# A two-layer graph network on one core: sums cut into pieces around the next products, and a fourth tile per octet that is not gathered

## The chip, the cores and the metric

One core of a Trainium2 chip. The metric is the device time of one execution in microseconds. Engines: TensorE (PE), VectorE (DVE), ScalarE (ACT), GpSimd (POOL), SyncE (SP).

## The reference, cut to what matters

200000 edges, sorted by their target `dst`, join 12500 nodes of 128 features. Two layers, all in float32:

```python
h = relu(layernorm(x))                                   # layer 0
msg = h[src] * (edge_attr_6 @ W_rbf.T)
agg = zeros.at[dst].add(msg)
x = x + silu(agg @ W1.T + b1) @ W2.T + b2
h = relu(layernorm(x))                                   # layer 1
msg = silu(concat(h[src], h[dst], edge_attr_16) @ M1 + mb1) @ M2 + mb2
agg = segment_sum(msg, dst)
x = x + h + silu(concat(h, agg) @ M3 + mb3) @ M4 + mb4
```

## The kernel before

The edges are cut into 196 chunks of 1024: 8 tiles (K) of 128 edges, one edge per partition. Eight chunks are an octet; a loop body handles one octet p, its chunks being the steps s = 0 to 7. Layer 0 gathers rows of `h_table`, layer 1 rows of `a_table` (h times the part of M1 for the source). For each chunk g:

- SyncE (`load_chunk`) waits until chunk g-4 is summed and loads the node numbers `idst` and the edge features. `gath`, the ring of messages, has four slots (RING).
- GpSimd (`gather_group`, L626) gathers one tile of 128 rows per indirect DMA.
- TensorE (`products`) multiplies the edge features with their weights into `ps_pre`; in layer 1 the same matmul holds a one-hot for the target's part, which TensorE turned before (`turn`, L1294) and ScalarE copied (`copy_turned`).
- VectorE (`mix`, L1092) multiplies (layer 1: adds) gathered rows and products, builds the one-hot of the next chunk (`build_onehot`, L1073) and adds the finished window of the chunk before to `acc` (`add_window`, L1126). In layer 1 ScalarE applies silu (`silu_messages`, L875).
- TensorE sums the eight tiles of messages by one-hot matmuls (`sum_messages`, L1350; in layer 1 also the degrees, L1355). ScalarE copies the sums (`copy_sums`), and TensorE multiplies them with the layer's weights (`project`, L1365 or L1367 and L1368), which add_window then adds.

TensorE's order in a step, written out by hand, is: project(g-1), in layer 1 turn(g+1), all sums of g, products(g+1). VectorE's is: mix(g), build_onehot(g+1), add_window(g-1), column fills. The matmuls of products need `ps_pre` free, that is mix(g) done.

Three tiles of 64 per octet are not gathered, from octet 3 on in layer 0 and from octet 1 on in layer 1 (FIRST_FILLED). All node features lie turned in SBUF (features on partitions, a column per node); SyncE loads a tile's 128 node numbers (`load_numbers`), ScalarE or VectorE loads them into registers in lots of 16 and copies column after column into `columns_act0`, `columns_act1`, `columns_dve0` (`fill_columns`, L773 and L1115). In layer 0 TensorE transposes such a tile back (L1334) and VectorE copies and mixes it (L1090, L1101); in layer 1 TensorE multiplies it into `ps_pre` (L1330). COLUMN_TILES says which chunk takes which tiles, ACT_FILLS and DVE_FILLS which step fills which columns.

Beside this the node blocks run, one per octet, at fixed steps: in layer 0 silu_block (s = 2), the block product with W2 (3), take_x2 (4), normalise2, turn_h and copy_ht (5), times_w1 and times_w3 (6), keep_c and the stores (7); in layer 1 silu_block (2), the block product (3), the residual (4).

## Time and profile before

| | |
|---|---|
| time, median of 3 runs | 3831.04 us (3827.08 to 3834.67) |
| profiled execution | 3832.11 us, span 3830.3 us |
| TensorE busy | 2826.9 us (74%) |
| VectorE busy | 1966.4 us (51%) |
| ScalarE busy | 1902.2 us (50%) |
| GpSimd busy | 2832.2 us (74%) |
| DMA | 286.02 MB, mean 75 GB/s |

Busy is the union of the times in which an engine executes; register loads, branches and semaphore instructions are not counted, so GpSimd can be without a pause at 74%. Layer 0 lies in about the first 1900 us of the span, layer 1 behind it. In the rows below a line of the order of time gives the start of an instruction (or of several alike), its duration, engine, line and tiles, and in brackets how long the engine was idle before it and what released it.

### The profile page before, as it was taken

The numbers are of one execution on the slowest core, as the hardware profiler recorded it, in microseconds if no ns is written. First come the engines' busy times: TensorE is split into PE (matmuls) and PEld (weight loads), VectorE is DVE, ScalarE is ACT, GpSimd is POOL, SyncE is SP. The second block draws the span as 40 slices with busy tenths as digits, with TensorE's granted clock in tenths as the row PEclk, the third lists the DMA queues.
The fourth block names the chain that finished last, engine by engine and source line by source line (L and its number), as shares of the span: only waits on it lengthen the run. The fifth ranks groups of instructions, "written<-read, shape, count | busy, mean of one in ns | idle before, by whom it ended". The sixth has DMA issues, their size and how long they took to land.

```text
span 3830.3 us, 94059 instructions
## 1 busy us (share of the span) xinstructions
PE 2826.9 (74%) x18180; PEld 2525.9 (66%) x18180; DVE 1966.4 (51%) x8392; ACT 1902.2 (50%) x12716; POOL 2832.2 (74%) x3011
## 2 busy tenths in 40 slices
PE   2877787778777867787757777777777777777777
PEld 2776676667676766676656666666666666666666
DVE  7435555555555555555424454445444544454444
ACT  7324444443444344434325566556555655565554
POOL 7677777777777777777657777777777777777775
PEclk9865666565656566666678888888888888888888
DMA  7222223222322232223222222222222222232222
GB/s 206 50 73 71 68 68 76 71 68 68 76 71 68 68 79 68 68 70 77 67 66 68 75 76 72 73 76 75 72 73 76 75 72 74 74 77 72 74 75 62
DMA packets 290704, 286.02 MB, mean 75 GB/s; under 512 B 137115, under 2 KB 235429, under 8 KB 288825
## 3 DMA queue, kind: packets, MB, share of 16 engines
q0 software_dynamic: 95872, 196.34, 20.2%
q1 hardware_dynamic: 179503, 65.68, 7.2%
q10 hardware_dynamic: 14765, 19.20, 1.8%
q14 instruction: 542, 4.44, 0.4%
q8 instruction: 22, 0.36, 0.0%
HBM read 248.89 MB, written 32.06 MB: 73 GB/s over the span
## 4 chain that ended last, share of the span: by engine, by line
POOL 38%; issue 22%; PE 22%; ACT 9%; DVE 5%; ACTq 2%; DMA 1%; DVEq 1%; POOLq 0%; SPq 0%
POOL gath L626 38%; PE psum L1350 11%; ACT columns_act L773 5%; PE psum L1327 4%; PE psum L1355 2%; DVE onehot L1073 2%; ACT gath L875 2%; PE psum L1294 1%; ACTq L769 1%; ACT node_rows_buf L701 1%; PE psum L1323 1%; DVE gath L1092 1%; DVE rel L1067 1%; DMA node_rows_buf<-in_x 0%; ACT deg L722 0%
## 5 line engine op out<-in xcount | busy, mean ns | idle before, releaser
L626 POOL DMA_INDIRECT gath<-a_table,idst x1495 | 1410.8, 944 | 494.4 <-issue 452.2
L626 POOL DMA_INDIRECT gath<-h_table,idst x1437 | 1358.5, 945 | 455.3 <-issue 436.8
L1350 PE MATMUL psum<-onehot,gath 128*128 128x112 f32 x6192 | 1173.0, 368 | 519.3 <-DVE gath L1092 411.7
L1350 PEld LDWEIGHTS psum<-onehot,gath 128*128 128x128 f32 x6192 | 1099.4, 275 | 562.4 <-DVE gath L1092 387.0
L1092 DVE TENSOR_TENSOR gath<-gath,psum 128x1024 f32<-128x1024 f32 (+2 forms) x388 | 454.7, 1172 | 1030.0 <-PE psum L1327 517.1
L773 ACT COPY columns_act<-early_rows 128x1 f32 x5376 | 537.5, 187 | 334.1 <-issue 333.9
L773 ACT COPY columns_act<-node_rows_buf 128x1 f32 x5888 | 587.8, 187 | 225.9 <-issue 223.0
L1323 PE MATMUL psum<-w_rbf_s,feats 6*128 6x128 f32 x3064 | 463.0, 361 | 6.0 <-ACT columns_act L773 4.3
L1115 DVE COPY columns_dve<-node_rows_buf 128x1 f32 x2944 | 347.1, 154 | 210.8 <-issue 210.8
L1073 DVE TENSOR_TENSOR onehot<-rel,psum 128x896 f32<-128x896 f32 x392 | 425.4, 1085 | 38.5 <-issue 22.6
L1323 PEld LDWEIGHTS psum<-w_rbf_s,feats 6*128 6x128 f32 x3064 | 416.7, 256 | 38.6 <-issue 31.6
L1294 PE MATMUL psum<-ident_h,onehot 128*112 128x128 bf16 x1564 | 134.5, 234 | 411.4 <-DVE onehot L1073 407.6
L1327 PE MATMUL psum<-win_b,early_rows 128*128 128x128 f32 x3128 | 425.6, 290 | 1.1 <-ACT early_rows L870 1.1
L1115 DVE COPY columns_dve<-early_rows 128x1 f32 x2688 | 315.3, 154 | 200.6 <-issue 200.6
L1327 PEld LDWEIGHTS psum<-win_b,early_rows 128*128 128x128 f32 x3128 | 386.2, 200 | 28.6 <-issue 14.7
L723 ACT COPY sums<-psum 128x112 f32<-128x112 f32 x392 | 95.6, 244 | 621.1 <-PE psum L1350 620.6
L1294 PEld LDWEIGHTS psum<-ident_h,onehot 128*112 128x112 bf16 x1564 | 111.0, 141 | 441.8 <-issue 441.7
L875 ACT ACTIVATE gath<-gath 128x1024 f32<-128x1024 f32 x196 | 205.9, 1051 | 216.5 <-DVE gath L1092 136.0
L870 ACT CAST early_rows<-psum 112x1024 f32<-112x1024 bf16 x196 | 196.1, 1000 | 116.7 <-PE psum L1294 110.3
L722 ACT COPY deg<-psum 1x112 f32<-1x112 f32 x196 | 47.3, 241 | 270.7 <-PE psum L1355 268.3
L1126 DVE TENSOR_TENSOR acc<-acc,psum 128x112 f32 x392 | 104.8, 267 | 134.3 <-PE psum L1365 121.0
L1355 PE MATMUL psum<-onehot,ones_h 128*1 128x112 bf16 x1564 | 139.6, 246 | 0.0
(151 smaller groups left out, 1998.1 us busy)
## 6 DMA issues: line engine op xcount, KB each, us to landing
gath<-a_table,idst POOLq DMA_INDIRECT x1495
gath<-h_table,idst POOLq DMA_INDIRECT x1437
early_rows<-in_ef SPq DMA_DIRECT2D x195, 64.0 KB
win_b<-b_table SPq DMA_DIRECT2D x196, 56.0 KB
feats<-in_rbf SPq DMA_DIRECT2D x382, 12.0 KB
idst<-in_ids SPq DMA_DIRECT2D x382, 8.0 KB
node_rows_buf<-in_x ACTq DMA_DIRECT2D x5, 1120.0 KB
h_table<-node_rows_buf ACTq DMA_DIRECT2D x5, 1120.0 KB
```

Of the source, the lines that this page charges most:

```text
L626: pool.indirect_dma_start(out=gath[0:rows, r, t, :], out_offset=None, in_=table, in_offset=bass.IndirectOffsetOnAxis(ap=idst[0:rows, r, t: ...
L773: last = nc.scalar.copy(columns[name][:, a + e:a + e + 1], by_node[:, bass.ds(node, 1)])
L870: nc.scalar.copy(lhs[0:WINDOW, r, 0:k * rows], ps_oht[0:WINDOW, 0:k * rows]).then_inc(turned_copied, 1)
L875: nc.scalar.activation(gath[0:rows, r, 0:k, :], gath[0:rows, r, 0:k, :], ACT.Silu).then_inc(messages_ready, 1)
L1073: nc.vector.tensor_tensor(onehot[0:rows, r % 2, 0:k, :], rel[0:rows, r % 2, 0:k].unsqueeze(2).broadcast_to([rows, k, WINDOW]), iota[0:rows ...
L1092: last = nc.vector.tensor_tensor(gv, gv, pre[0:rows, 0:n, :], ALU.add if layer else ALU.mult)
L1115: last = nc.vector.tensor_copy(columns[name][:, a + e:a + e + 1], by_node[:, bass.ds(node, 1)])
L1294: last = nc.tensor.transpose(ps_oht[0:WINDOW, t * rows:(t + 1) * rows], oh[:, t, 1:2 * WINDOW:2], ident_h[0:rows, 0:rows])
L1323: last = nc.tensor.matmul(into[0:rows, t, :], tile[row, a * rows:(a + 1) * rows], w_rbf_s[row, :], start=True, stop=True)
L1327: last = nc.tensor.matmul(ps_pre[0:rows, t, :], lhs[:, r, t * rows:(t + 1) * rows], win_b[:, r, :], start=True, stop=n < 0)
L1350: last = nc.tensor.matmul(ps_sum, messages[:, t, :], onehot[0:rows, r % 2, t, :], start=(t == 0), stop=(t == k - 1))
L1355: last = nc.tensor.matmul(ps_deg, ones_h[0:rows, :], oh[:, t, 1:2 * WINDOW:2], start=(t == 0), stop=(t == k - 1))
```

## The change

- *A fourth tile per octet*, "half", at chunk 2 (layer 0) or chunk 6 (layer 1). Its columns 64 to 127 are filled from SBUF as before, by ScalarE in layer 0 (steps 5 to 7) and by VectorE in layer 1 (32 columns each in steps 0 and 4). Its rows 0 to 63 are fetched by SyncE: 16 registers are loaded, and one DMA per row goes from the table to the new tile `sync_rows`, 16 rows in each of four steps (SYNC_STEPS). VectorE mixes the upper rows out of `sync_rows` and the lower ones out of the turned columns.
- *The sums in pieces.* TensorE's step is now: sums of tiles 0 to 3 of g (layer 1: 0 to 2), in layer 1 turn(g+1), project(g-1), in layer 1 the sums of tiles 3 and 4, products(g+1), the rest of the sums (and the degrees). In layer 1 sums and degrees alternate between two banks of PSUM, and the wait for the copy of the sums falls away there.
- *ScalarE in layer 1* copies the sums of g-1 behind the silu of g, and then the turned one-hot; its fills lie behind both, 32 columns in each of the eight steps, act0 for the octet that follows.
- *Smaller*: load_block of the first x_block of layer 1 moves behind the first chunk loads, the bias matmul of the block product no longer waits for its input, the warm Silu stands ahead of the last copy of layer 0, and in the last group part 7 moves from r = 3 to r = 2.

The core of the diff:

```diff
-COLUMN_TILES = ({4: ("act0",), 6: ("act1", "dve0")}, {4: ("act0",), 7: ("act1", "dve0")})
+COLUMN_TILES = ({2: ("half",), 4: ("act0",), 6: ("act1", "dve0")}, {2: ("act0",), 6: ("half",), 7: ("act1", "dve0")})
 ACT_FILLS = ({0: (("act0", 0, 48),), 1: (("act0", 48, 96),), 2: (("act0", 96, 128), ("act1", 0, 16)),
-              3: (("act1", 16, 64),), 4: (("act1", 64, 128),)},
-             {0: (("act0", 0, 48),), 1: (("act0", 48, 96),), 2: (("act0", 96, 128),),
-              3: (("act1", 0, 48),), 4: (("act1", 48, 96),), 5: (("act1", 96, 128),)})
+              3: (("act1", 16, 64),), 4: (("act1", 64, 128),), 5: (("half", 64, 80),),
+              6: (("half", 80, 112),), 7: (("half", 112, 128),)},
+             {0: (("act1", 0, 32),), 1: (("act1", 32, 64),), 2: (("act1", 64, 96),), 3: (("act1", 96, 128),),
+              4: (("act0", 0, 32),), 5: (("act0", 32, 64),), 6: (("act0", 64, 96),), 7: (("act0", 96, 128),)})
 DVE_FILLS = ({0: ("dve0", 0, 32), 1: ("dve0", 32, 64), 2: ("dve0", 64, 96), 3: ("dve0", 96, 112),
               4: ("dve0", 112, 128)},
-             {1: ("dve0", 0, 32), 2: ("dve0", 32, 64), 3: ("dve0", 64, 96), 4: ("dve0", 96, 112),
-              5: ("dve0", 112, 128)})
+             {0: ("half", 64, 96), 1: ("dve0", 0, 32), 2: ("dve0", 32, 64), 3: ("dve0", 64, 96), 4: ("half", 96, 128),
+              5: ("dve0", 96, 128)})
+SUMMED_AHEAD0 = (4, 4)
+SUMMED_AHEAD1 = (3, 5)
+SYNC_STEPS = ((0, 1, 2, 3), (2, 3, 4, 5))
...
+            def fetch_rows(layer, q, p, n):
+                sp.wait_ge(numbers_loaded[layer]["half"], ...)
+                lo = n * LOT
+                _, nodes_of = nc.values_load_multi_w_load_instructions(
+                    numbers["half"][0:1, lo:lo + LOT], engines=(mybir.EngineType.SP,), min_val=0, max_val=N_NODES - 1,
...
+                for e, node in enumerate(nodes_of):
+                    sp.dma_start(sync_rows[lo + e:lo + e + 1, :], table[bass.ds(node, 1), :]
+                                 ).then_inc(sync_rows_landed[layer], 16)
...
-            def step(q, i, r, fills=()):
+            def step(q, i, r, fills=(), first=False):
                 silu_messages(q, i, r)
+                if not first:
+                    copy_sums(1, g - 1, r + 1)
                 if following(i, r):
                     copy_turned(q, *following(i, r))
-                for name, first, end in fills:
-                    fill_columns(1, q, i[0], name, first, first + LOT)
-                copy_sums(1, g)
-                for name, first, end in fills:
-                    fill_columns(1, q, i[0], name, first + LOT, end)
+                for name, lo, end in fills:
+                    fill_columns(1, q, i[0] if isinstance(i, tuple) else 0, name, lo, end)
...
+                if names == ("half",):
+                    dve.wait_ge(sync_rows_landed[layer], 16 * HALF * octet_count(layer, q, i[0]))
+                    last = nc.vector.tensor_tensor(gath[0:HALF, r, n, :], sync_rows[:, :], ps_pre[0:HALF, n, :],
+                                                   ALU.add if layer else ALU.mult)
...
                 def step(q, i, r, first=False):
+                    k = shape_of(i, r)[0]
+                    cuts = (SUMMED_AHEAD1 if layer else SUMMED_AHEAD0) if following(i, r) else (k // 2, k // 2)
+                    sum_messages(layer, q, i, r, 0, cuts[0])
+                    if layer and following(i, r):
+                        turn(q, *following(i, r))
                     if not first:
                         project(layer, q * N_CHUNKS + RING * number(i) + r - 1)
-                    if layer and following(i, r):
-                        turn(q, *following(i, r))
-                    sum_messages(layer, q, i, r)
+                    if cuts[1] > cuts[0]:
+                        sum_messages(layer, q, i, r, *cuts)
                     if following(i, r):
                         products(layer, q, *following(i, r))
+                    sum_messages(layer, q, i, r, cuts[1], k)
```

## Rows read from the trace of the kernel before

**Rows 1.** The profile page, part 4, the chain that ended last, shares by engine.

```profile
...
POOL 38%; issue 22%; PE 22%; ACT 9%; DVE 5%; ACTq 2%; DMA 1%; DVEq 1%; POOLq 0%; SPq 0%
...
```

**Rows 2.** Waits of GpSimd (POOL): us in total, times, longest us.

```profile
...
POOL gath L626 <- issue: 889.0, 2917, 0.3
POOL gath L626 <- DMA idst<-in_ids: 60.7, 15, 39.1
...
```

**Rows 3.** Busy time: an octet of each layer, then two groups of sums.

```profile
core 0: us, PE busy (x) PEld busy (x) DVE busy (x) ACT busy (x) POOL busy (x), PEclk, DMA share, GB/s
...
845.00:921.40 76.40, 57.95 (x305) 52.42 (x304) 43.49 (x191) 34.66 (x282) 57.80 (x62) 0.59 0.29 71
2403.30:2479.50 76.20, 55.81 (x432) 50.10 (x432) 37.84 (x165) 44.76 (x290) 57.60 (x61) 0.87 0.29 74
...
2434.70:2436.70 2.00, 2.00 (x18) 1.89 (x19) 1.45 (x13) 1.96 (x15) 1.70 (x2) 1.00 0.25 66
2462.30:2466.00 3.70, 3.70 (x18) 3.50 (x19) 1.32 (x12) 2.19 (x17) 2.79 (x4) 0.50 0.21 55
...
```

**Rows 4.** Waits, whole span: VectorE for the gathers of layer 0.

```profile
...
DVE gath L1092 <- DMA gath<-h_table,idst: 118.3, 39, 8.2
...
DVE gath L1090 <- DMA gath<-h_table,idst: 48.5, 18, 3.1
...
```

**Rows 5.** Order of time, VectorE, layer 1: start us, us, engine, line, tiles, idle.

```profile
...
2430.71 1.22 DVE L1092 TENSOR_TENSOR gath<-gath,psum 128x1024 f32<-128x1024 f32 x1 [2.77 <-PE psum L1327]
...
2433.11 0.26 DVE L1126 TENSOR_TENSOR acc<-acc,psum 128x112 f32 x1
...
2439.30 1.22 DVE L1092 TENSOR_TENSOR gath<-gath,psum 128x1024 f32<-128x1024 f32 x1 [0.18 <-PE psum L1327]
...
2451.53 0.27 DVE L1126 TENSOR_TENSOR acc<-acc,psum 128x112 f32 x1 [0.20 <-PE psum L1368]
...
```

**Rows 6.** Order of time, ScalarE (ACT), layer 1: the silu of a chunk's messages.

```profile
...
2433.49 1.05 ACT L875 ACTIVATE gath<-gath 128x1024 f32<-128x1024 f32 x1
...
```

**Rows 7.** Order of time, TensorE (PE), layer 1.

```profile
...
2433.34 0.63 PE L1294 MATMUL psum<-ident_h,onehot 128*112 128x128 bf16 x8 [2.06 <-DVE onehot L1073]
2434.69 2.01 PE L1350 MATMUL psum<-onehot,gath 128*128 128x112 f32 x16 [0.71 <-ACT gath L875]
...
2450.62 0.37 PE L1367 MATMUL psum<-sums,m_s 128*128 128x112 f32 x2
...
2460.47 1.07 PE L1294 MATMUL psum<-ident_h,onehot 128*112 128x128 bf16 x8 [2.26 <-DVE onehot L1073]
2462.26 3.72 PE L1350 MATMUL psum<-onehot,gath 128*128 128x112 f32 x16 [0.72 <-ACT gath L875]
...
2466.71 2.05 PE L1327 MATMUL psum<-win_b,early_rows 128*128 128x128 f32 x16
...
```

**Rows 8.** Order of time, VectorE, layer 0.

```profile
...
895.11 1.22 DVE L1092 TENSOR_TENSOR gath<-gath,psum 128x1024 f32<-128x1024 f32 x1
...
897.62 0.26 DVE L1126 TENSOR_TENSOR acc<-acc,psum 128x112 f32 x1
...
904.07 1.22 DVE L1092 TENSOR_TENSOR gath<-gath,psum 128x1024 f32<-128x1024 f32 x1
...
```

**Rows 9.** Order of time, TensorE, layer 0.

```profile
...
862.01 3.06 PE L1323 MATMUL psum<-w_rbf_s,feats 6*128 6x128 f32 x16
...
865.48 1.04 PE L1395 MATMUL psum<-ident,h_block 125*128 125x125 f32 x4
...
896.38 3.69 PE L1350 MATMUL psum<-onehot,gath 128*128 128x112 f32 x16 [4.96 <-DVE gath L1092]
...
```

**Rows 10.** Order of time, ScalarE, layer 0: the normalising of a block.

```profile
...
862.25 1.65 ACT L741 ACTIVATE h_block<-x_block,nmr,rstd 125x128 f32<-125x128 f32 x4
...
```

**Rows 11.** Order of time, SyncE's DMA issues, layer 1.

```profile
...
2416.33 0.36 SPq L494 DMA_DIRECT2D idst<-in_ids  x1
2416.89 0.32 SPq L500 DMA_DIRECT2D early_rows<-in_ef  x1
...
```

More of the change, by code:

```diff
@@ L212, in gnn_kernel, with ps_sum, ps_deg @@
         ps_oht = psum[:, 2, :].bitcast(BF16)
-        ps_sum = psum[:, 3, 0:WINDOW]
-        ps_deg = psum[0:1, 3, 256:256 + WINDOW]
+        def ps_sum(layer, r):
+            return psum[:, 5 if layer and r % 2 else 3, 0:WINDOW]
+        def ps_deg(r):
+            return psum[0:1, 5 if r % 2 else 3, 256:256 + WINDOW]
         ps_proj = psum[:, 4, 0:WINDOW]
@@ L574, in load_octet @@
                                     load_next(p - 1)
+                    if layer:
+                        sp.wait_ge(a_stored, done(32 * BLOCKS))
+                    else:
+                        sp.wait_ge(h_stored, H_STORES)
                     for s in range(OCTET):
@@ L762, in fill_columns @@
             def fill_columns(layer, q, p, name, first, end):
-                if first == 0:
-                    act.wait_ge(numbers_loaded[layer][name], 16 * octet_count(layer, q, p))
+                if first == (HALF if name == "half" else 0):
+                    act.wait_ge(numbers_loaded[layer][name], 16 * fills_so_far(layer, name, q, p))
                     act.sem_inc(waited["act"], 1)
@@ L837, in octet @@
                                     block_part0(8, p - 1)
-                        if not isinstance(p, int):
-                            for fill in ACT_FILLS[0].get(s, ()):
+                        for fill in ACT_FILLS[0].get(s, ()):
+                            if not isinstance(p, int) or (ahead(0, fill[0]) and p == FIRST_FILLED[0] - 1):
                                 fill_columns(0, q, p, *fill)
@@ L891, in _ @@
                 for s in range(OCTET):
-                    step(q, s // RING, s % RING)
+                    step(q, s // RING, s % RING, [f for f in ACT_FILLS[1].get(s, ()) if ahead(1, f[0])], first=(s == 0))
                 with act.Fori(1, OCTETS) as p:
@@ L1106, in fill_columns @@
                 by_node = h2_t if layer else h_t
-                if first == 0:
-                    dve.wait_ge(numbers_loaded[layer][name], 16 * octet_count(layer, q, p))
+                if first == (HALF if name == "half" else 0):
+                    dve.wait_ge(numbers_loaded[layer][name], 16 * fills_so_far(layer, name, q, p))
                     dve.sem_inc(waited["dve"], 1)
@@ L1276, in _ @@
         def _(pe):
-            pe.wait_ge(consts_ready, 5)
+            pe.wait_ge(consts_ready, 6)
             pe.wait_ge(ident_ready, 2)
@@ L1317, in products @@
                 for name in by_column:
-                    pe.wait_ge(columns_ready[layer][name], done(octet_count(layer, q, i[0])))
+                    if ahead(layer, name):
+                        pe.wait_ge(columns_ready[layer][name], fills_so_far(layer, name, q, i[0]))
+                    else:
+                        pe.wait_ge(columns_ready[layer][name], done(octet_count(layer, q, i[0])))
                 for t in range(k):
```

138 lines of the change are left out of this document (86 added, 52 removed).

## The prediction

> **What bounds the kernel now.** I read the chain that ended last first, then GpSimd's waits, then the busy time of one whole octet (8 chunks) in each layer, and last the order of time of the engines inside an octet. The chain puts 38% of the span on the gathers and 22% on "issue" [rows 1]; the two belong together, because "issue" is mostly the pause between one gather and the next. GpSimd pauses 2917 times for 0.3 us, 889.0 us in all, and waits for nothing else but 60.7 us on node numbers [rows 2]. So it is never free: an octet of 61 gathers takes 76.4 us in layer 0 and 76.2 us in layer 1, 57.8 and 57.6 us of it busy [rows 3], which is 1.25 us per gather. The rest is close behind. In layer 1 no row of that octet shows room: a step (one chunk) costs VectorE 8.6 us where it fills 32 columns [rows 5], and eight steps have to fit in 76.2. In layer 0 VectorE waits 118.3 + 48.5 us for gathers [rows 4], over 23 octets about 7 us each at most, since a wait for several things is put down to the last; I count 5.3 us of real room.
>
> One more thing is read here, TensorE's clock. Eight tiles of sums take 2.01 us where 1.00 of the clock is granted and 3.72 us where 0.50 is (2.4 and 1.2 GHz) [rows 3, 7]. In layer 0 the sums come after an idle time of up to 5 us and take 3.69 us [rows 9]; in layer 1 the idle times are about 2 us and the slow and the fast sums take turns [rows 7].
>
> **What the change removes.** One gather of 61 per octet, in 21 octets of layer 0 and 23 of layer 1: 44 x 1.25 = 55 us, if the gathers go on setting the pace. The new pace would be 60 x 1.25 = 75 us per octet. The x_block load that is moved behind the first chunk loads, and the Silu table load moved ahead of the last copy, are worth 0 to 5 us at the seam of the layers; I take 3.
>
> **What it adds to VectorE, and this decides.** Its program per step stays as it was: mix(g), one-hot(g+1), add_window(g-1), column fills, mix(g+1). add_window waits for TensorE's project(g-1). Before, project(g-1) stood first in TensorE's step, before the wait for mix(g), and was done by the time that VectorE asked. Now it stands behind the first piece of the sums of chunk g, and so behind mix(g) itself. Queued behind the waiting add_window are the fills and, behind these, the next mix, for which everybody waits.
>
> *Layer 1.* Before, add_window starts 2.40 us after the mix (2430.71 to 2433.11), and the next mix comes 6.19 us after it, with two lots of 16 columns between (2439.30) [rows 5]. Now, from the start of the mix: it takes 1.22 us [rows 5]; ScalarE's silu takes 1.05 [rows 6], with 0.2 us of handing over this is 2.47. Then come three of eight tiles of sums, 0.75 us fast or 1.40 slow; the turn of the one-hot, about 0.5 of its 0.63 fast, as the next group overlaps it, or 1.07 slow; and the projection, of which add_window starts 0.91 us after its start (2450.62 to 2451.53), slow by estimate 1.3 [rows 5, 7]. The sum is 4.6 us fast, 6.2 us slow, where there were 2.4. With 6.19 behind it a two-lot step lasts 10.8 or 12.4 us. Before there were three such steps and two with one lot; the fourth tile brings four lots more, so that six of eight steps (0 to 5) have two. I take the clock half and half, as rows 7 show it: 11.6. The octet: steps 0, 1, 2, 3 and 5: 58.0; step 4 with the block product ahead of its sums and the residual on VectorE, 12.8 (1.2 more, an estimate); steps 6 and 7 have no fill and are bound by TensorE: 2.47, the three tiles, turn, projection 0.8, two more tiles 0.5, products 2.05 [rows 7], which is 7.1 us fast and 9.3 slow. With the mixing of the column tiles (0.4) and ScalarE's two lots, which now also stand there and hold up the next silu by nearly 1 us, I take 8.5 each. Together 87.8 us instead of 76.2: +11.6 x 23 = 267 us. With the clock always fast it is 81.5 (+122 us), always slow 94.5 (+421 us).
>
> *Layer 0.* There is no silu, so the delay is smaller. Before, add_window comes 2.51 us after the mix (895.11 to 897.62) and the next mix 6.45 us after it [rows 8]. Now: mix 1.27, half of the sums 1.85 (half of 3.69 [rows 9]), projection 0.6 (between the 0.37 of [rows 7] and its double), handing over 0.1: 3.8 us, slow; 2.7 fast. That is +1.3 for each of steps 1, 2 and 3. Step 2 also mixes the half tile in three small operations: +0.8 (three operations on a tile, less an eighth of the mix; an estimate). In step 4 the block product stands ahead of the projection as before, and now the tail of chunk 3's sums and the first half of chunk 4's as well: +3.7 slow, +1.95 fast, I take 2.9. Step 5 on TensorE: its turn_h used to follow the products at once, with ScalarE's normalising hidden under them. Now the tail of the sums stands between, and ScalarE copies the sums only after it; so the copy (0.3, an estimate), normalising 1.65 [rows 10] and 0.15 of handing over lie open ahead of turn_h's 1.04 [rows 9]: +2.1. Steps 0 and 5 gain 0.3 each, because TensorE has only half of the sums left ahead of the products (3.06 us slow [rows 9]). The sum is 1.3 x 3 + 0.8 + 2.9 + 2.1 - 0.6 = 9.1 us. Of it 5.3 goes into the room that the gathers left: +3.8 x 21 = 80 us. With the clock always fast the additions are about 4.7 us and the octet ends at 75.5 to 76, -13 us.
>
> *ScalarE* gets 64 columns more in layer 0 (four lots, each 16 copies and their register loads, about 2.5 us as an estimate), in steps 5 to 7, where it waited for sums; hidden, at worst 2.5 us once per octet. In layer 1 it keeps 256 columns, now even over the steps; the copy of the sums no longer waits behind a lot, which is a gain that the sum above already holds. *The second bank* for the sums of layer 1 takes TensorE's wait for their copy away; it was short, 0 to 0.5 us.
>
> *SyncE* gets 64 one-row DMAs per octet, 16 in each of four steps. No one-row DMA with a register address stands in the trace. The nearest rows are its load of idst, 0.36 us and 0.56 us to the next issue, and the next, 0.32 [rows 11]. So 16 rows cost from 5.1 us (issue alone) to 9 us, plus about 1 us of register loads: I take 10, by the pitch of 0.56. With the chunk's own loads a step is 11.3 to 12.1 us, four times per octet, and the others 1.3 to 2.1. The node numbers for the gathers queue behind these rows and come up to 10 us later, but they are issued two chunks ahead. At the longer steps forecast that is hidden.
>
> **How the clock rule stands to this.** The rows show fast and slow sums taking turns after idle times of 2 us, and slow ones after 5 us. The Trainium skill, "TensorE: Matmul & The Clock Gate", section "HAM oscillation — how this bites in real kernels", says that bursts of matmuls divided by waits begin at the low clock every time. By it alone every step that leaves TensorE idle for long would begin slow, which is rival 4; the rows of layer 1 bear it out by half.
>
> **The sum.** The profiled execution took 3832.1 us (span 3830.3), 1.1 us over the median of 3831.0. 3832 + 267 + 80 - 3 = 4176 us.
>
> **Rivals.** (1) *The same mechanism with TensorE fast throughout*: +122 - 13 - 3, so 3938 us. For it: products in layer 1 are nearly always fast. Against it: the idle times get longer. (2) *The gathers stay the bound*, and the change does what it takes away: 3832 - 55 - 3 = 3774 us. For it, GpSimd has no room at all today. It needs six two-lot steps within (75 - 17 - 1.2) / 6 = 9.5 us, so add_window at 3.3 us after the mix in layer 1; mix, silu and hand-over alone take 2.47, so sums and projection would have to cost next to nothing. Or VectorE's register loads would have to run during its wait, which rows 5 and 8 don't show. (3) *SyncE's rows come late in layer 0*: mix(2) waits for the last of 64. Four steps of 1.3 + 1.0 + 16 t us and some 4.4 us of wait and landing have to fit in the 51 us from mix(5) to mix(2) of my steps; at t = 0.56 it takes 49, so it decides from t = 0.6. At 0.7 it is 7 us late, 147 us in 21 octets: 4323 us. (4) *Every first piece is slow*, because the new steps leave TensorE idle for 4 to 5 us, as those of layer 0 do today: 94.5 us per octet in layer 1, 3832 + 421 + 80 - 3 = 4330 us. The half of layer 1's sums that are fast come after shorter idle times, so its rows don't exclude it. (5) *It evens out* within 0.2%: the gathers gain 26 us in layer 0 and layer 1 loses that.
>
> **How the numbers follow.** Forecast 0.40; rival 1 0.20; rival 2 0.14; rival 3 0.12; rival 4 0.10; rival 5 0.04. A measurement of this kernel can tell about 0.2% (8 us) from no change. Slower 0.82, same 0.04, faster 0.14. The range goes from 3880 (below rival 1) to 4340 (above rivals 3 and 4); it leaves out rival 2 and little else. The likeliest time is 4176 us.
>
> **What would show it.** The steps are right if VectorE's line for acc shows a large wait for the projection (2 us a step, some 400 to 700 us in all, against little today), if GpSimd begins to wait for node numbers, if an octet lasts near 88 us in layer 1 and 80 in layer 0, and if turn_h waits for normalising. SyncE's row pitch is seen directly. I am wrong if GpSimd's waits stay at "issue" alone, if an octet of layer 1 lasts 75 us, or if VectorE's next mix comes under 9.5 us after the last one in steps with two lots.

## The result, and the profile after

The changed kernel takes 4552.8 us (median of 4 runs, 4544.4 to 4553.7), beside 3832.9 for the kernel before on the same chip: a ratio of 1.187 [1.185, 1.190]. It is 720 us slower. The forecast of 4176 us had the direction and the main wait right, and is 377 us short. The time lies outside the range as well, 213 us above its upper end. One of the four runs of g1 below, 3995 us, was in a slower state of the chip and is left out of its time.

The page of the changed kernel, the lines that answer to the small table of before and to [rows 1]: busy time by engine, the granted clock of TensorE in 40 slices, the queue that loads instructions, the chain that ended last.

```profile
span 4550.8 us, 109638 instructions
...
PE 3253.2 (71%) x18247; PEld 2941.3 (65%) x18247; DVE 2185.6 (48%) x9973; ACT 2073.0 (46%) x14253; POOL 2787.8 (61%) x2968
...
PEclk9865555555555555555777677777767677676777
...
q14 instruction: 799, 6.55, 0.5%
...
PE 38%; issue 19%; DVE 16%; ACT 12%; DVEq 9%; POOL 3%; ACTq 2%; DMA 1%; SPq 0%; POOLq 0%
```

The gathers have left the chain (38% to 3%). TensorE, VectorE and ScalarE share it now, which is how a chain looks in which each waits for the next in turn. GpSimd's busy time fell by 44 us, about what 44 gathers less should give (0.94 us busy each), and it counts for nothing. TensorE has about as many instructions (18247 for 18180) and is busy for 426 us longer; that is mostly the clock, and the digits of layer 1 show it (8 before, 6 and 7 now).

The waits of the changed kernel (total us, times, longest) answer to [rows 2] and [rows 4]:

```profile
POOL gath L677 <- issue: 887.7, 2641, 6.2
POOL gath L677 <- DMA idst<-in_ids: 829.7, 247, 48.3
...
DVE acc L1186 <- PE psum L1435: 670.9, 196, 6.4
PE psum L1415 <- ACT gath L926: 629.1, 195, 6.3
...
DVE acc L1186 <- PE psum L1432: 486.3, 191, 11.4
...
PE psum L1386 <- ACT columns_act L824: 98.0, 41, 3.8
```

VectorE's add_window waits for the projection in nearly every chunk: 3.4 us each in layer 1 (L1435), 2.5 us in layer 0 (L1432), 1157 us in all, where the prediction expected some 400 to 700. GpSimd waits 829.7 us for node numbers, where it was 60.7: the numbers are loaded as buffers come free, and the chain frees them too late. The last line is a wait that I had not forecast; it comes back below.

**Octets.** GpSimd makes 61 gathers per octet before the change and 60 after it, so the gathers in a stretch of 1200 us of layer 0 and of 1000 us of layer 1 give the mean octet. Before: 959 and 802 gathers, 61 / 959 x 1200 = 76.3 us and 76.1 us. After: 811 and 626 gathers, 88.8 us and 95.9 us. One octet of each layer in the changed kernel, from the view of busy times, beside [rows 3]:

```profile
core 0: us, PE busy (x) PEld busy (x) DVE busy (x) ACT busy (x) POOL busy (x), PEclk, DMA share, GB/s
1118.28:1207.50 89.22, 63.05 (x308) 56.14 (x308) 45.68 (x196) 41.63 (x340) 57.74 (x62) 0.56 0.25 62
3324.82:3421.45 96.63, 71.14 (x434) 65.40 (x434) 45.49 (x230) 44.98 (x289) 54.42 (x58) 0.72 0.23 58
```

The granted clock of the octet of layer 1 fell from 0.87 to 0.72, that of layer 0 from 0.59 to 0.56. (12.5 x 21) + (19.8 x 23) = 718 us: the octets account for the whole loss, and nothing is left for the seam of the layers or the ends. The forecast had 80.0 and 87.8 us.

**A step of layer 1.** VectorE, the changed kernel, in order of time (start, duration, engine, line, tiles, idle before), from step 7 into step 1; it answers to [rows 5]:

```profile
3354.12 0.27 DVE L1186 TENSOR_TENSOR acc<-acc,psum 128x112 f32 x1 [1.90 <-PE psum L1435]
3357.75 1.22 DVE L1148 TENSOR_TENSOR gath<-gath,psum 128x1024 f32<-128x1024 f32 x1 [3.36 <-issue]
...
3366.10 0.27 DVE L1186 TENSOR_TENSOR acc<-acc,psum 128x112 f32 x1 [5.87 <-PE psum L1435]
...
3372.89 1.22 DVE L1148 TENSOR_TENSOR gath<-gath,psum 128x1024 f32<-128x1024 f32 x1
...
3379.13 0.27 DVE L1186 TENSOR_TENSOR acc<-acc,psum 128x112 f32 x1 [3.76 <-PE psum L1435]
...
3385.40 1.09 DVE L1148 TENSOR_TENSOR gath<-gath,psum 128x896 f32<-128x896 f32 x1
```

In step 1 add_window starts 6.24 us after the mix (3372.89 to 3379.13). The forecast put 6.2 for a slow clock and 4.6 for a fast one. The next mix follows 6.27 us behind (forecast 6.19). TensorE in the same stretch, answering to [rows 7]; first the end of step 7, then step 1:

```profile
3351.98 0.89 PE L1415 MATMUL psum<-onehot,gath 128*128 128x112 f32 x6 [0.99 <-ACT gath L926]
...
3375.35 1.59 PE L1415 MATMUL psum<-onehot,gath 128*128 128x112 f32 x6 [3.55 <-ACT gath L926]
3376.74 1.06 PE L1354 MATMUL psum<-ident_h,onehot 128*112 128x128 bf16 x8
3377.59 0.71 PE L1434 MATMUL psum<-sums,m_s 128*128 128x112 f32 x2
3378.23 0.77 PE L1435 MATMUL psum<-deg,mb_s 1*128 1x112 f32 x2
3378.93 1.20 PE L1415 MATMUL psum<-onehot,gath 128*128 128x112 f32 x4
3379.92 3.65 PE L1390 MATMUL psum<-win_b,early_rows 128*128 128x128 f32 x16
```

After 0.99 us of idle time three tiles of sums take 0.89 us, after 3.55 us they take 1.59, and the products behind them are slow too (3.65 us, where [rows 7] have 2.05). The first sums are not always so. In the stretch from 2600 to 3600 us, steps 1, 2, 3 and 5 have 41 such groups of three tiles, behind 2.5 to 5.7 us of idle time: 27 take 1.5 to 1.6 us, 7 take 0.89, and 7 lie between. The products that follow take 2.9 to 3.65 us in all of them. What the forecast took half and half is slow in most steps.

The place of the loop's turn is on ScalarE (the changed kernel, order of time):

```profile
3357.02 1.58 ACT L824 COPY columns_act<-node_rows_buf 128x1 f32 x16 [0.94 <-issue]
3361.11 1.06 ACT L926 ACTIVATE gath<-gath 128x1024 f32<-128x1024 f32 x1 [2.51 <-issue]
```

The mix of step 0 ends at 3358.97 (3357.75 + 1.22), and the silu could start then. ScalarE ends its fills of step 7 at 3358.60 (3357.02 + 1.58); in the code only the end of its loop stands between them and the silu, and it starts 2.14 us after the mix. In step 0 add_window therefore comes 8.35 us after the mix instead of 6.2.

**The steps, means.** The distances between the starts of VectorE's mixes in the same stretches, over 9 to 15 octets (us; "before" and "after" are the two kernels, "forecast" is what the prediction added in layer 0 and the length it gave in layer 1):

| step | L0 before | L0 after | more | forecast | L1 before | L1 after | forecast |
|---|---|---|---|---|---|---|---|
| 0 | 10.9 | 10.4 | -0.6 | -0.3 | 7.8 | 15.4 | 11.6 |
| 1 | 9.2 | 11.2 | 2.0 | 1.3 | 12.2 | 12.0 | 11.6 |
| 2 | 8.7 | 10.3 | 1.6 | 2.1 | 9.6 | 12.8 | 11.6 |
| 3 | 8.7 | 10.2 | 1.5 | 1.3 | 9.1 | 12.4 | 11.6 |
| 4 | 12.1 | 16.0 | 3.9 | 2.9 | 9.4 | 11.6 | 12.8 |
| 5 | 8.9 | 10.0 | 1.1 | -0.3 | 11.2 | 12.7 | 11.6 |
| 6 | 8.1 | 9.6 | 1.5 | 2.1 (turn_h) | 8.3 | 11.3 | 8.5 |
| 7 | 9.6 | 11.0 | 1.4 | 0 | 9.2 | 8.1 | 8.5 |

### The profile page after: what moved, and what is told of

It reads as the page before. It is cut to its first block, busy times and chain, and to the rows that moved or that the text cites. A ratio compares the mean times of both kernels' runs of the same rounds, so it can differ in the third digit from the quotient of the medians.

```text
span 4550.8 us, 109638 instructions
## 1 busy us (share of the span) xinstructions
PE 3253.2 (71%) x18247; PEld 2941.3 (65%) x18247; DVE 2185.6 (48%) x9973; ACT 2073.0 (46%) x14253; POOL 2787.8 (61%) x2968
## 4 chain that ended last, share of the span: by engine, by line
PE 38%; issue 19%; DVE 16%; ACT 12%; DVEq 9%; POOL 3%; ACTq 2%; DMA 1%; SPq 0%; POOLq 0%
PE psum L1415 15%; DVEq L1171 8%; PE psum L1386 7%; DVE columns_dve L1175 7%; ACT gath L926 4%; ACT columns_act L824 4%; DVE gath L1148 4%; POOL gath L677 3%; PE psum L1354 3%; PE psum L1435 2%; DVE columns_half L1175 2%; PE psum L1390 2%; PE psum L1434 2%; PE psum L1474 2%; PE psum L1432 1%
## 5 line engine op out<-in xcount | busy, mean ns | idle before, releaser
L1415 PE MATMUL psum<-onehot,gath 128*128 128x112 f32 x6192 | 1332.3, 377 | 1080.6 <-ACT gath L926 629.1
L1415 PEld LDWEIGHTS psum<-onehot,gath 128*128 128x128 f32 x6192 | 1172.0, 278 | 1207.9 <-issue 775.2
L1390 PE MATMUL psum<-win_b,early_rows 128*128 128x128 f32 x3128 | 617.7, 378 | 3.2 <-ACT early_rows L921 3.2
L1390 PEld LDWEIGHTS psum<-win_b,early_rows 128*128 128x128 f32 x3128 | 597.7, 292 | 4.4 <-ACT early_rows L921 3.6
L1386 PE MATMUL psum<-w_rbf_s,feats 6*128 6x128 f32 x3064 | 526.7, 399 | 100.6 <-ACT columns_act L824 98.0
L1386 PEld LDWEIGHTS psum<-w_rbf_s,feats 6*128 6x128 f32 x3064 | 475.8, 290 | 137.2 <-issue 74.6
L1175 DVE COPY columns_half<-node_rows_buf 128x1 f32 x1472 | 173.1, 154 | 110.4 <-issue 110.4
L824 ACT COPY columns_half<-early_rows 128x1 f32 x1408 | 139.3, 187 | 101.9 <-issue 101.9
L1354 PE MATMUL psum<-ident_h,onehot 128*112 128x128 bf16 x1564 | 180.9, 286 | 3.1 <-DVE onehot L1124 3.1
L1354 PEld LDWEIGHTS psum<-ident_h,onehot 128*112 128x112 bf16 x1564 | 173.6, 190 | 4.6 <-issue 4.6
```

The lines of the kernel that those rows point to most:

```text
L824: last = nc.scalar.copy(columns[name][:, a + e:a + e + 1], by_node[:, bass.ds(node, 1)])
L1175: last = nc.vector.tensor_copy(columns[name][:, a + e:a + e + 1], by_node[:, bass.ds(node, 1)])
L1354: last = nc.tensor.transpose(ps_oht[0:WINDOW, t * rows:(t + 1) * rows], oh[:, t, 1:2 * WINDOW:2], ident_h[0:rows, 0:rows])
L1386: last = nc.tensor.matmul(into[0:rows, t, :], tile[row, a * rows:(a + 1) * rows], w_rbf_s[row, :], start=True, stop=True)
L1390: last = nc.tensor.matmul(ps_pre[0:rows, t, :], lhs[:, r, t * rows:(t + 1) * rows], win_b[:, r, :], start=True, stop=n < 0)
L1415: last = nc.tensor.matmul(ps_sum(layer, r), messages[:, t, :], onehot[0:rows, r % 2, t, :], start=(t == 0), stop=(t == k - 1))
```

## The experiments

All ratios are to runs of the kernel before on the same chip; a ratio is worked out from all the runs and need not be the quotient of two medians. The octets come from the count of gathers in the same two stretches as above.

| kernel | us | ratio | octet L0 | octet L1 |
|---|---|---|---|---|
| before | 3832.9 | 1 | 76.3 | 76.1 |
| changed | 4552.8 | 1.187 [1.185, 1.190] | 88.8 | 95.9 |
| e2, fourth tile alone | 3879.1 | 1.012 [1.008, 1.017] | 76.3 | 78.8 |
| e3, pieces alone | 4347.7 | 1.133 [1.130, 1.136] | 87.4 | 88.4 |
| e4, no rows by SyncE | 4525.5 | 1.179 [1.176, 1.183] | 88.8 | 95.4 |
| e1, add_window behind the fills | 4129.7 | 1.077 [1.073, 1.080] | 85.7 | 79.8 |
| f4, e1 with a tail of one tile in layer 0 | 4038.9 | 1.053 [1.049, 1.056] | 82.6 | 79.9 |
| g1, e1 without a tail in layer 0 | 3973.0 | 1.032 [1.025, 1.038] | 80.0 | 80.1 |
| f1, e1 with whole sums in layer 0 | 3909.3 | 1.021 [1.018, 1.024] | 76.7 | 79.7 |
| f2, f1 with step 7 free | 3873.2 | 1.011 [1.008, 1.014] | 77.3 | 77.8 |
| g3, changed, step 7 free | 4467.5 | 1.166 [1.164, 1.169] | 89.2 | 92.3 |
| g4, changed, TensorE kept busy | 4419.9 | 1.154 [1.151, 1.157] | 88.9 | 91.5 |
| f3, fourth tile alone, step 7 free | 3821.2 | 0.997 [0.995, 0.999] | 76.3 | 75.7 |
| g2, f3 without the fourth tile | 3829.0 | 0.999 [0.997, 1.000] | 76.2 | 76.2 |

### Which half of the change costs the time: e2, e3, e4

e2 keeps the fourth tile and puts the order of TensorE and ScalarE back; e3 keeps the pieces and takes the fourth tile and its fills out; e4 is the changed kernel without SyncE's rows, so it leaves rows 0 to 63 of the fourth tile out of the computation. Both e2 and e3 keep ScalarE's fills in all eight steps of layer 1. Cuts in the diffs are marked by "...".

```diff
 (e2, ScalarE's step in layer 1, then TensorE's step)
-                if not first:
-                    copy_sums(1, g - 1, r + 1)
                 if following(i, r):
                     copy_turned(q, *following(i, r))
...
+                copy_sums(1, g, r)
...
-                    sum_messages(layer, q, i, r, 0, cuts[0])
+                    if not first:
+                        project(layer, q * N_CHUNKS + RING * number(i) + r - 1)
                     if layer and following(i, r):
                         turn(q, *following(i, r))
-                    if not first:
-                        project(layer, q * N_CHUNKS + RING * number(i) + r - 1)
-                    if cuts[1] > cuts[0]:
-                        sum_messages(layer, q, i, r, *cuts)
+                    sum_messages(layer, q, i, r, 0, k)
                     if following(i, r):
                         products(layer, q, *following(i, r))
-                    sum_messages(layer, q, i, r, cuts[1], k)
 (e3)
-COLUMN_TILES = ({2: ("half",), 4: ("act0",), 6: ("act1", "dve0")}, {2: ("act0",), 6: ("half",), 7: ("act1", "dve0")})
+COLUMN_TILES = ({4: ("act0",), 6: ("act1", "dve0")}, {2: ("act0",), 7: ("act1", "dve0")})
...
-             {0: ("half", 64, 96), 1: ("dve0", 0, 32), 2: ("dve0", 32, 64), 3: ("dve0", 64, 96), 4: ("half", 96, 128),
+             {1: ("dve0", 0, 32), 2: ("dve0", 32, 64), 3: ("dve0", 64, 96),
               5: ("dve0", 96, 128)})
...
-HALF_LAYERS = (0, 1)
+HALF_LAYERS = ()
 (e4)
-HALF_LAYERS = (0, 1)
+HALF_LAYERS = ()
...
+            nc.gpsimd.memset(sync_rows[:, :], 0.0).then_inc(consts_ready, 1)
...
-                    dve.wait_ge(sync_rows_landed[layer], 16 * HALF * octet_count(layer, q, i[0]))
```

> The fourth tile alone: TensorE's order of sums and projection and ScalarE's order in layer 1 as in the kernel before, all else as changed. Theory A: the loss is gone, 3770 to 3900 us; the gathers' 55 us show as far as the other engines keep up. Theory B: most of the loss stays, above 4300 us.

> The sums in pieces and ScalarE's new order without the fourth tile (61 gathers per octet, no rows by SyncE, two-lot steps of VectorE in layer 1 only at s = 1, 2, 3 and 5). Theory A: every add_window still waits, but two steps of layer 1 lose their fill: about 88 us per octet in layer 1 and 88 in layer 0, 4250 to 4450 us. Theory B: near the kernel before, 3800 to 3900 us.

> The changed kernel without SyncE's 64 row DMAs per octet and without VectorE's wait for them; sync_rows holds zeros, so the rows 0 to 63 of the fourth tile are left out of the computation. Theory A: SyncE's rows are hidden, 4480 to 4553 us. Theory C (the rows hold up the node numbers and through them the gathers): below 4350 us.

Beside its own runs of before (3840.8 us) the tile alone costs 38 us, the pieces alone 507 us, both together 720 us. So the pieces, with the order of ScalarE that belongs to them, are the cause, and each half makes the other dearer: 175 us are in neither alone. On top of the pieces the tile costs 213 us. With it VectorE fills in six steps of layer 1 instead of four, with two lots in each, behind a late add_window: an octet of 88.4 becomes 95.9, 7.5 x 23 = 172 us, and layer 0 adds 1.4 x 21 = 29 us. Without the pieces the tile costs 2.7 us per octet of layer 1, and f3 below takes these away without touching VectorE's lots. All three came within the times expected. e4 does without SyncE's 64 DMAs per octet: 27 us less, and the octets of layer 0 don't move. Rival 3 is out. SyncE's own rows show why (the changed kernel, layer 0, order of time), beside [rows 11]:

```profile
1142.79 6.42 SPq L553 DMA_DIRECT2D sync_rows<-h_table  x16
```

16 rows take 6.42 us, 0.40 us for each, where the forecast took 0.56 and rival 3 decided from 0.6.

### Is it the place of add_window on VectorE: e1

Only the order on VectorE changes: its fills go ahead of add_window. Nothing about TensorE, ScalarE or the tile is touched.

```diff
...
                     mix(layer, q, i, r)
                     if following(i, r):
                         build_onehot(layer, q, *following(i, r), q * N_CHUNKS + c)
+                    if fill:
+                        fill_columns(layer, q, i[0], *fill)
                     if not first:
                         add_window(layer, q, c - 1)
...
-                            step(q, group(s, p), s % RING)
-                            if s in DVE_FILLS[layer] and not isinstance(p, int):
-                                fill_columns(layer, q, p, *DVE_FILLS[layer][s])
+                            step(q, group(s, p), s % RING,
+                                 fill=DVE_FILLS[layer].get(s) if not isinstance(p, int) else None)
...
```

> The changed kernel with one edit: in VectorE's step the column fills stand before add_window(g-1), not behind it. Theory A (VectorE waits in add_window for a projection that now stands behind mix and silu, and its fills and the next mix queue behind that wait): the wait moves under the fills, a two-lot step of layer 1 falls from 12.5 us to some 9.3 us (then TensorE's own loop), an octet from 96 to about 78 us, layer 0 from 89 to about 78; the whole 3830 to 4000 us. Theory B (the fourth tile itself, its four more lots on VectorE and its rows on SyncE, is what costs): within 50 us of 4553.

423 us of the 720 go. That is less than expected: 4129.7 us lies 130 above the upper end of 4000. VectorE in layer 1 of e1:

```profile
3008.69 1.22 DVE L1148 TENSOR_TENSOR gath<-gath,psum 128x1024 f32<-128x1024 f32 x1 [1.39 <-PE psum L1391]
3012.01 1.87 DVE L1175 COPY columns_dve<-node_rows_buf 128x1 f32 x16 [0.17 <-issue]
...
3017.95 0.27 DVE L1186 TENSOR_TENSOR acc<-acc,psum 128x112 f32 x1 [0.75 <-issue]
3018.14 1.09 DVE L1148 TENSOR_TENSOR gath<-gath,psum 128x896 f32<-128x896 f32 x1
```

add_window comes 9.26 us after the mix and nobody minds: the fills ran while the projection was under way, and the next mix comes 9.45 us after the last. The octet of layer 1 falls from 95.9 to 79.8 us (78 were expected). That is the heart of the forecast, a wait with the fills queued behind it, shown directly. Layer 0 gains only 3.1 us per octet, and stays at 85.7, where 78 were expected: there it is something else.

### What costs layer 0 its time: f4, g1, f1

All three are e1 with another cut of layer 0's sums. f4: seven tiles, projection, products, one tile. g1: four tiles, projection, four tiles, products. f1: projection, all eight, products, as before the change.

```diff
 (f4; g1 has (4, 8))
-SUMMED_AHEAD0 = (4, 4)
+SUMMED_AHEAD0 = (7, 7)
 (f1, in TensorE's step)
+                    if layer == 0:
+                        if not first:
+                            project(0, q * N_CHUNKS + RING * number(i) + r - 1)
+                        sum_messages(0, q, i, r, 0, k)
+                        if following(i, r):
+                            products(0, q, *following(i, r))
+                        return
```

> As e1_add_late (4130 us; its octet of layer 0 takes 85.8 us, TensorE waits 184 us there for columns of ScalarE), with the sums of layer 0 cut behind tile 6 instead of tile 3, so that one tile and not four lies behind the products. Theory D (in layer 0 the tail delays the copy of the sums, and ScalarE's fills are queued behind that copy, so that the columns come late): most of the 184 us goes, an octet of layer 0 falls to 79 to 82 us, the whole to 4000 to 4060 us. Theory E (what is left in layer 0 is the projection's place, not the tail): the projection now comes still later, so 4130 to 4200 us.

> As e1_add_late, with TensorE's order of layer 0 as in the kernel before (projection first, all sums, products); the pieces stay in layer 1. An octet of layer 0 should fall from 85.8 to the 75.9 us of e2_tile_alone: 21 x 9.9 = 208 us less, about 3920 us (3890 to 3950). If the fills of layer 0 are late for another reason than the pieces, above 4000.

> The kernel with add_window ahead of VectorE's fill (4129.7 us), and in layer 0 the last four sums go ahead of the next products; the projection keeps its place behind the first four. Tail theory: the sums after the products hold up ScalarE's copy of sums and so its fills and TensorE's own next products; without them the octet of layer 0 goes from 85.8 back to 75.8 to 78 us, which is 21 x 8 to 10 = 165 to 210 us: 3920 to 3965 us. Rival, the early projection itself costs layer 0 its time: the octet stays above 83 us and the time above 4070. Layer 1 stays at 79.8 us an octet in both.

From e1 to g1 only the place of four tiles changes, from behind the next products to ahead of them: 157 us less, an octet of 80.0 instead of 85.7. That is a little short of what was expected (165 to 210 us, an octet of 75.8 to 78); the median is 8 us above the upper end, and the runs go from 3933 to 3981 us. The last 3.3 us (g1 to f1, 64 us; f1 came as expected) go when the projection returns to its place ahead of the sums. In layer 0, taken in this order, about two thirds of what e1 leaves is the tail and one third the late projection. The steps show where the tail bites: from e1 to g1, step 4 goes from 13.3 to 11.3 us, step 5 from 12.4 to 10.0, step 6 from 9.6 to 8.3. TensorE in the changed kernel, ahead of the chunk that has act0:

```profile
1121.39 0.64 PE L1432 MATMUL psum<-sums,w_s 128*128 128x112 f32 x2
1124.66 3.09 PE L1386 MATMUL psum<-w_rbf_s,feats 6*128 6x128 f32 x16 [2.63 <-ACT columns_act L824]
...
1156.85 1.07 PE L1463 MATMUL psum<-ident,h_block 125*128 125x125 f32 x4 [2.15 <-ACT h_block L792]
```

VectorE's mix of that chunk begins with the copy of the turned tile:

```profile
1128.28 0.29 DVE L1146 COPY gath<-psum 128x128 f32<-128x128 f32 x1 [2.99 <-PE psum L1397]
```

ScalarE copies the sums of a chunk after its tail, and its fills and its normalising stand behind that copy (and, ahead of act0's last lots, the block's silu, as before the change). So the columns are ready 2.63 us late for the products, and the mix 2.99 us later than VectorE could do it. The total of this wait is 98.0 us in 41 waits in the changed kernel, 4.3 us in 6 before. In e1, g1 and f1, in this order, it is:

```profile
PE psum L1387 <- ACT columns_act L824: 183.9, 42, 6.7
PE psum L1387 <- ACT columns_act L824: 65.1, 42, 2.1
PE psum L1387 <- ACT columns_act L824: 93.1, 42, 2.7
```

From e1 to g1 the wait falls by 118.8 us, 5.7 us per octet, just as much as the octet does. In f4 it is 121.9: 3.0 us per octet less than in e1, beside 3.1 less per octet. (f4's 4038.9 us is within the 4000 to 4060 expected; its octet of 82.6 is a little over the 79 to 82, and of the 184 us of wait, most of which should have gone, two thirds stay.) That speaks for a tail that acts by way of ScalarE's late columns. But the total of the wait is no price by itself: in f1, without tail and without late projection, it is 93.1 us, nearly that of the changed kernel, and the octet takes 76.7 us. There the gathers set the pace again (GpSimd waits 13.0 us for node numbers in the 1200 us of layer 0, and 150.7 in e1), so that the wait costs next to nothing.

### The turn of ScalarE's loop: f2, g3

The last step of the loop over octets is freed of ScalarE's fills (act0 is filled in steps 4 to 6), and the numbers of act0 are loaded at step 4 of SyncE instead of step 2, where SyncE had to wait for ScalarE's fill of step 7. f2 does it on f1, g3 on the changed kernel. The two edits were not run apart.

```diff
...
-              4: (("act0", 0, 32),), 5: (("act0", 32, 64),), 6: (("act0", 64, 96),), 7: (("act0", 96, 128),)})
+              4: (("act0", 0, 48),), 5: (("act0", 48, 96),), 6: (("act0", 96, 128),)})
...
-NUMBERS_LOADED_AT = ({0: ("act0",), 1: ("act1", "dve0"), 4: ("half",)}, {0: ("act1",), 1: ("half",), 2: ("act0",), 3: ("dve0",)})
+NUMBERS_LOADED_AT = ({0: ("act0",), 1: ("act1", "dve0"), 4: ("half",)}, {0: ("act1",), 1: ("half",), 3: ("dve0",), 4: ("act0",)})
...
```

> As f1_late_whole0, with step 7 of layer 1 free of ScalarE's fills (act0 in steps 4 to 6, 48, 48 and 32 columns) and SyncE loading act0's numbers at step 4 instead of step 2, where it waits for ScalarE's last fill. Theory F (at the turn of the loop ScalarE comes 2.5 us late to the silu because its fill of step 7 stands just ahead): 23 x 2.5 = 58 us less than f1, about 3860 us. If the turn of the loop costs the same behind any instruction: within 20 us of f1.

> The changed kernel, with step 7 of layer 1 free of ScalarE's fills and the numbers of act0 loaded at step 4 instead of 2. With whole sums this brought 58 us beside the tile alone. Theory of the exposed loop turn: the step from 7 to 0 takes 15.1 us in the changed kernel against 12.5 of its neighbours, 2.6 x 21 = 55 us: 4480 to 4500 us. Rival, the lengthened fills of steps 4 to 6 take it back, as VectorE's chain is bound by the late add_window there: 4540 to 4570 us.

f2: 36 us less than f1, where 58 were expected (or under 20, if the turn cost the same behind any instruction). g3: 85 us less than the changed kernel, 13 more than I had expected at best. In g3 the step from mix 0 to mix 1 of layer 1 takes 11.9 us on average instead of 15.4, and add_window comes 5.1 us after the mix instead of 8.6. That is more than the 2.14 us of the late silu: the idle time ahead of the sums of step 0 falls from about 4.8 us to 2.2 to 2.6, and six of nine groups are fast (0.89 us), where none of the ten of the changed kernel was. The other steps changed by 0.7 us at most. The same edits are worth 85 us here and 36 us in f2; how much someone waits for the silu would explain the difference, but that was not tried.

### The clock by itself: g4

Eight products of 128 x 128 with unused results stand behind the last sums in steps 0 to 5 of layer 1.

```diff
...
                     sum_messages(layer, q, i, r, cuts[1], k)
+                    if layer and isinstance(i, tuple) and not isinstance(i[0], int) and (i[1], r) < (1, 2):
+                        for _ in range(8):
+                            nc.tensor.matmul(psum[:, 2, 0:128], ident[:, :], ident[:, :], start=True, stop=True)
```

> The changed kernel with eight extra 128 x 128 products on TensorE behind the last sums of steps 0 to 5 of layer 1; their results are used nowhere. It tests the term of the clock. If the low clock in steps 0 to 5 is what makes the stretch from the mix to add_window 6.2 us instead of 4.6, and it can be held high by work in TensorE's gap, the step falls by up to 1.6 us: 126 steps, 165 to 220 us less: 4330 to 4390 us. If the clock is not what sets this stretch, or the extra products do not raise it: 4540 to 4570 us; if the extra products are themselves in the way of the next turn, above 4570.

Extra work makes the kernel 133 us faster. Busy times of the same 1000 us of layer 1, first the changed kernel, then g4:

```profile
2600.00:3600.00 1000.00, 719.76 (x4495) 659.87 (x4494) 476.45 (x2399) 466.50 (x2997) 589.16 (x626) 0.73 0.23 59
```

```profile
2600.00:3600.00 1000.00, 814.54 (x5779) 747.16 (x5778) 499.81 (x2502) 491.06 (x3160) 618.53 (x656) 0.82 0.24 62
```

The granted clock rises from 0.73 to 0.82, and GpSimd makes 656 gathers instead of 626. From the mix to add_window the mean falls from 5.8 to 5.0 us in step 1 and from 6.2 to 4.8 in step 2. This shows that the low clock costs the changed kernel at least 133 us. It is less than the 165 to 220 us expected, because the clock is not always held; two steps of g4 on TensorE, behind no idle time and behind 3.75 us:

```profile
3351.13 0.82 PE L1415 MATMUL psum<-onehot,gath 128*128 128x112 f32 x6
...
3356.69 2.05 PE L1517 MATMUL psum<-ident 128*128 128x128 f32 x16
3362.49 0.89 PE L1415 MATMUL psum<-onehot,gath 128*128 128x112 f32 x6 [3.75 <-ACT gath L926]
3363.22 0.61 PE L1354 MATMUL psum<-ident_h,onehot 128*112 128x128 bf16 x8
3363.67 0.64 PE L1434 MATMUL psum<-sums,m_s 128*128 128x112 f32 x2
...
3365.92 3.65 PE L1390 MATMUL psum<-win_b,early_rows 128*128 128x128 f32 x16
```

The second step starts fast after 3.75 us of idle time (0.89, not 1.59) and is slow from the projection on, so that its products are slow all the same.

### The fourth tile with step 7 free: f3, and what the tile is worth in it: g2

f3 is e2 (the fourth tile, whole sums) with step 7 free as in g3. g2 is f3 without the fourth tile.

> As e2_tile_alone (3879 us, 78.8 us per octet of layer 1), with step 7 of layer 1 free of ScalarE's fills and act0's numbers loaded at step 4. Theory F: 2 to 2.5 us per octet less, 3820 to 3840 us. Otherwise within 20 us of 3879.

> Whole sums, step 7 of layer 1 free of ScalarE's fills and the numbers of act0 loaded at step 4, but three tiles an octet instead of four (61 gathers). It shows what the fourth tile is worth once step 7 is free: the same with the tile took 3821.2 us. If the tile's 44 gathers are worth their 55 us less the longer waits of GpSimd (43 us): 3821 + 12 = 3833 us; if the shift of the fills itself brought the gain and the tile nothing: 3815 to 3821 us; if the tile brings all 55 us: 3876.

f3 takes 3821.2 us, 0.9972 [0.9954, 0.9990] of the kernel before: faster by 0.3%, 58 us less than e2, within the 3820 to 3840 expected. GpSimd's waits in f3, then in g2, beside [rows 2]:

```profile
POOL gath L677 <- issue: 877.4, 2824, 5.0
POOL gath L677 <- DMA idst<-in_ids: 104.1, 63, 45.8
```

```profile
POOL gath L676 <- issue: 889.0, 2914, 1.1
POOL gath L676 <- DMA idst<-in_ids: 60.7, 18, 29.7
```

The gathers set the pace again, and the 44 gathers less are 55 us less of pace. But the waits for numbers grow from 60.7 to 104.1 us, and pauses of up to 5.0 us appear under "issue". g2 takes 3829.0 us, 8 us more than f3, where 12 more were expected. The intervals of the two overlap, so that a gain from the tile is likely but not shown. On GpSimd it is there, and most of it is handed back by GpSimd's longer waits.

## Why the prediction was wrong in size

**Right, and shown.** That add_window's wait moves behind the mix and holds up the fills queued behind it (e1: 423 us come back when only that order is changed). Its slow value in layer 1, 6.2 us, measured 6.24, with 6.2 to 6.8 us behind it on average (6.19 in the sum). Its value in layer 0, 3.8 us, measured 3.88 to 3.89 in steps 0, 1, 3 and 5. turn_h's new wait for the normalising, 2.1 us, measured 2.15. GpSimd's change of releaser. SyncE's rows nearly hidden (27 us in e4), at 6.4 us a step for the 10 taken. That the gathers would win nothing (rival 2), and that slower fills don't even it out (rival 5).

**Wrong in layer 1: 95.9 us per octet for 87.8.** Three terms of the sum were mis-sized.
- *"I take the clock half and half."* Rival 4's condition, given 0.10, came in most steps (27 of the 41 groups above). Steps 1, 2, 3 and 5 average 12.5 us, where the half-and-half value was 11.6 and the slow value 12.4: 3.5 us per octet, of which 2.6 lie ahead of add_window (6.05 us on average for 5.4) and 0.9 behind it. [rows 7] had sums close behind idle times of about 2 us, some fast and some slow; [rows 9] had sums at the low clock behind 5 us. Rival 4 itself said that the new steps leave TensorE idle for 4 to 5 us (2.5 to 5.7 us in the changed kernel), and so the nearest row was that of layer 0. The Trainium skill, "TensorE: Matmul & The Clock Gate", section "HAM oscillation — how this bites in real kernels", has the bursts between waits begin at the low clock each time. The changed kernel bears this out in most steps; its seven groups at 0.89 us behind 3.2 to 4.2 us of idle time do not, nor does the step of g4 that begins at 0.89 us after 3.75 us, and there the measurement decides.
- *"steps 6 and 7 have no fill and are bound by TensorE ... I take 8.5 each"*. Step 7 has 8.1, but step 6 has 11.3, 2.8 us more. The sum has the products at 2.05 us, fast, even in its slow value of 9.3. In step 6 they are slow, as behind the sums of step 1 above (3.65 us for a whole group), and the next mix waits for them. That adds 1.6 us to the slow value, and the mixing and the lots that the sum names stand on top.
- *"In layer 1 it keeps 256 columns, now even over the steps"* (ScalarE): the sum held nothing for the fill in step 7, which is followed by the branch of ScalarE's loop. Before, no fill stood in steps 6 and 7, and the branch lay in idle time. Step 0 has 15.4 us for 11.6, and g3, which frees step 7, gets 3.5 of these 3.8 us back.

Step 4 went the other way, 11.6 for 12.8: it is the step in which add_window comes after 4.8 us on average, near the fast value. 3.5 + 2.8 + 3.8 - 1.2 (step 4) - 0.4 (step 7) = 8.5 us, the difference of the table's columns (96.3 and 87.8), and x 23 it is 196 us.

**Wrong in layer 0: 88.8 us for 80.0.** Two steps of the working failed, the room and the additions.
- *"Of it 5.3 goes into the room that the gathers left."* The octet grew by 12.5 us, where 9.1 - 5.3 = 3.8 were forecast. VectorE's waits for gathers did go: in the 1200 us of layer 0 its mixes waited 69 us for them before the change, and not once after it. But a wait for a gather is room only up to the next late input, and the products that the same mixes need ended close behind. Before the change, at the chunk with act0 (VectorE, then TensorE, order of time):

```profile
921.90 0.29 DVE L1090 COPY gath<-psum 128x128 f32<-128x128 f32 x1 [2.81 <-DMA gath<-h_table,idst]
921.30 0.47 PE L1334 MATMUL psum<-ident,columns_act 128*128 128x128 f32 x1
```

  VectorE waited 2.81 us for the gather, and the turned tile had been ready for 0.13 us. Counted so, over all the waits for gathers of this stretch, the room was 33 us, by estimate 2.1 us per octet and not 5.3.
- *The sum of 9.1 us.* With 2.1 us of room the additions were 14.6 us, by the same estimate. In the table the excess over the forecast stands in step 1 (+0.7), step 4 (+1.0), step 5 and step 7 (+1.4 each). What the sum does not have is the fills of *"ScalarE ... hidden"*: I followed the late copy of the sums to turn_h (2.1 us, right), but not to the fills, which stand behind the same copy. TensorE's wait for their columns is 4.7 us per octet in the changed kernel (98.0 / 21) and 0.2 before. How much of the additions this wait makes was shown only with e1's order on VectorE, where taking the tail away shortens both the wait and the octet by 5.7 us (g1); in the changed kernel itself the tail was not taken out alone, so its share there stays open.

Together 8.5 x 23 + 8.8 x 21 = 380 us, the whole distance from 4176 to 4552.8. The range ended at 4340 because no rival joined the slow clock of layer 1 with a layer 0 that has little room. The octet of rival 4, 94.5 us, was within 1.4 us of layer 1, in part by luck, as it holds nothing for the turn of ScalarE's loop (3.8 us); the price of layer 0 was the same 80 us in every slow rival, and it was the least certain number of all.

## What to carry to other kernels

When an edit moves a producer behind another wait, list what is queued behind the consumer's wait on its engine, and put work that waits for nothing there ahead of it: one such swap gave back 423 of 720 us here. Follow every copy that comes later to all that stands behind it on its engine, not only to the one reader in view; and a row that shows an engine waiting for X tells of room only until the next latest input arrives. For TensorE's clock, take the rows whose idle time is like that of the new schedule, not like that of the old one; and look at which engine has no idle time left at the turn of its loop.

## What the runs showed of the hardware

- *One-row DMAs.* SyncE issues 16 DMAs of one row with an address from a register in 6.42 us, 0.40 us each.
- *More work, less time.* 1056 extra instructions of products in 1000 us of layer 1 raised the granted clock there from 0.73 to 0.82, and with them in layer 1 the kernel takes 133 us less.
- *Pauses of GpSimd.* All kernels with the fourth tile, and none of the three without it, show pauses of up to 5.0 to 6.3 us under "issue" in front of one gather. In the changed kernel they come 266 us apart in layer 0 (1347.77, 1615.10, 1880.46), which is three octets, and 139 to 151 us apart in layer 1 (2967.76, 3118.75, 3257.70), so not at one place of the octet. One of them:

```profile
2960.93 0.94 POOL L677 DMA_INDIRECT gath<-a_table,idst  x1 [0.30 <-issue]
2967.76 0.94 POOL L677 DMA_INDIRECT gath<-a_table,idst  x1 [5.89 <-issue]
2969.00 0.94 POOL L677 DMA_INDIRECT gath<-a_table,idst  x1 [0.30 <-issue]
```

Their pages also show 799 packets of the instruction queue (590 in e4, which has such pauses as well), and those of before, e3 and g2, whose longest pause is 0.3 to 1.1 us, 542 to 544. The Trainium skill, "Runtime: NRT & Kernel Launch", section "Instruction fetch mechanics", has a taken branch stall when its target has to be fetched first. The counts of packets speak for it, the distances of more than one octet do not by themselves; that the pauses are such fetches was not tried and stays open.
